# Between two attention layers: the chunk loop reordered across chunks, its PSUM banks laid out anew, and the rotation's sum formed in PSUM

**Trace summary.** One profiled execution on the slowest core, in us unless ns is written; L12 is line 12 of the kernel. 1 busy time (PEld: TensorE's weight loads), 2 busy tenths in 40 slices (PEclk: granted clock), 3 DMA queues, 4 the chain that ended last, 5 costly groups with the idle time before them and its releaser, 6 DMA issues.

```text
span 857.7 us, 10990 instructions
## 1 busy us (share of the span) xinstructions
PE 740.4 (86%) x3796; PEld 337.3 (39%) x3796; DVE 413.4 (48%) x1016; ACT 401.3 (47%) x578; POOL 162.4 (19%) x188
## 2 busy tenths in 40 slices
PE   5987499999985838484869999998999999999996
PEld 2545122222332616152412222232437538548345
DVE  3688233333567585865514333336462572462524
ACT  1243599999773232333459898877212112122110
POOL 0012333222335312020112432323200200000000
PEclk9996599999997887787969999999999999999998
DMA  8201223322200000001344444555000000000000
GB/s 288 81 1 33 53 52 59 53 51 48 49 1 1 1 0 13 0 0 16 61 81 75 79 79 76 83 99 157 1 0 1 0 25 1 0 24 0 24 1 25
DMA packets 31473, 36.36 MB, mean 42 GB/s; under 512 B 7664, under 2 KB 19629, under 8 KB 31261
## 3 DMA queue, kind: packets, MB, share of 16 engines
q1 hardware_dynamic: 31413, 35.60, 20.3%
HBM read 12.74 MB, written 2.10 MB: 17 GB/s over the span
## 4 chain that ended last, share of the span: by engine, by line
PE 67%; DVE 13%; ACT 10%; issue 5%; SPq 3%; DMA 1%; POOL 0%; DVEq 0%; ACTq 0%; POOLq 0%
PE ps L1730 15%; PE ps L1248 13%; PE ps L1231 11%; PE ps L1754 8%; ACT probs L1307 7%; PE ps L1425 3%; PE ps L1412 3%; PE ps L608 2%; PE ps L393 2%; PE ps L609 2%; DVE stats L284 1%; PE ps L685 1%; PE ps L427 1%; PE ps L1740 1%; PE ps L709 1%
## 5 line engine op out<-in xcount | busy, mean ns | idle before, releaser
L1307 ACT ACTIVATE probs<-ps 128x1024 f32<-128x1024 f32 (+3 forms) x384 | 278.8, 837 | 65.2 <-PE ps L1231 63.9
L1231 PE MATMUL ps<-ops_mem 99*128 99x512 bf16 (+3 forms) x768 | 167.6, 337 | 25.8 <-issue 19.0
L1248 PE MATMUL ps<-probs,vstat 128*32 128x512 f32 (+3 forms) x1536 | 166.6, 506 | 6.3 <-DVE raw L1167 3.2
L1730 PE MATMUL ps<-ops_mem,parts_mem 128*128 128x512 f32 x320 | 146.1, 602 | 1.2 <-DVE probs L1782 1.2
L1325 POOL TENSOR_SCALAR_AFFINE_SELECT probs<-probs 128x512 f32<-128x512 f32 x128 | 87.0, 681 | 229.5 <-ACT probs L1307 228.4
L1231 PEld LDWEIGHTS ps<-ops_mem 99*128 99x128 bf16 x768 | 56.1, 99 | 184.2 <-ACT probs L1307 111.1
L1167 DVE COPY raw<-ps 128x512 f32<-128x512 f32 x32 | 22.1, 692 | 170.2 <-PE ps L1248 170.1
L1676 ACT ACTIVATE ops_mem<-ps 128x512 f32<-128x512 f32 x40 | 23.9, 597 | 141.3 <-PE ps L1730 141.3
L1730 PEld LDWEIGHTS ps<-ops_mem,parts_mem 128*128 128x128 f32 x320 | 58.5, 190 | 67.8 <-issue 65.1
L1754 PE MATMUL ps<-parts_mem,probs 128*128 128x256 f32 x320 | 70.5, 380 | 0.0
L1754 PEld LDWEIGHTS ps<-parts_mem,probs 128*128 128x128 f32 x320 | 60.4, 190 | 8.3 <-issue 0.5
(11 more groups left out here) (172 smaller groups left out, 736.1 us busy)
## 6 DMA issues: line engine op xcount, KB each, us to landing
ops_mem<-parts_mem SPq DMA_DIRECT2D x288, 64.0 KB
yT<-in_xT SPq DMA_DIRECT2D x4, 512.0 KB, 7.7
xres<-in_x SPq DMA_DIRECT2D x1, 2048.0 KB, 14.5
ops_mem<-parts_mem SPq DMA_DIRECT2D x48, 32.0 KB
out<-ops_mem SPq DMA_DIRECT2D x3, 512.0 KB, 2.9
rope<-in_rope SPq DMA_DIRECT2D x1, 1024.0 KB, 6.9
parts_mem<-in_wg SPq DMA_DIRECT2D x2, 512.0 KB, 5.0
parts_mem<-in_wu SPq DMA_DIRECT2D x2, 512.0 KB, 6.9
```

Of the source, the lines that this page charges most:

```text
L1231: last = nc.tensor.matmul(ps[:, 2 * (n % 3) + h % 2, 0:CH - lo], kT[0:KDIM, buf, h if kh == GH else 0, kt * P:(kt + 1) * P], qT[0:KDIM, bu ...
L1248: last = nc.tensor.matmul(ps[32 * h:32 * h + 32, av_bank(i, c), lo:CH], vstat[:, i % 2, kt, h if kh == GH else 0, :], probs[:, s % PRING, ...
L1307: nc.scalar.activation(probs[:, s % PRING, 2 * pair:2 * pair + 2, 0:CH - lo], ps[:, 2 * (n % 3):2 * (n % 3) + 2, 0:CH - lo], ACT.Exp, scal ...
L1730: last = nc.tensor.matmul(ps[:, 4 + 2 * (e % 2) + m, :], w, xT[:, kk, :], start=kk == 0, stop=kk == 1)
```

**Old kernel.**

| what | us |
|---|---|
| time, median of 3 | 859.75 |
| the profiled execution: time, and its span | 859.45, 857.7 |
| busy in the span: PE, DVE, ACT, POOL | 740.4, 413.4, 401.3, 162.4 |
| stretch 321 to 356 (35 us): PE, PEld, DVE, ACT, POOL busy | 27.82, 16.90, 21.42, 11.83, 5.71 |
| granted TensorE clock in that stretch | 0.84 |
| one chunk on DVE: sum with the residual / statistics, 4 tiles | 1.2 / 1.4 |
| aggregate and reciprocal root, 316.96 to 320.1 | 3.2 |
| one rotation's two products on DVE / one subtraction / the maximum | 1.41 / 0.69 / 0.68 |
| ACT: a norm of 4 tiles / a rounding to bf16 / a square | 2.07 / 0.59 to 0.62 / 0.69 |
| attention of layer 1: first score product starts | 435.3 |

**Reference program.**

```python
x = _layernorm(x + _L0_attn_ref(x, Wq, bq, Wk, bk, Wv, bv, Wo, bo, alpha))
x = _layernorm(x + _L0_ffn_ref(x, weight, bias))     # rounds x in blocks of 32 to mxfp4, then x @ weight.T + bias
# layer 1, attention
Q = proj(Wq, bq); K = proj(Wk, bk); V = proj(Wv, bv)
Q = Q * cos + _rotate_half(Q) * sin
K = K * cos + _rotate_half(K) * sin
scores = jnp.einsum('bhqd,bhkd->bhqk', Q, K) / scale
attn = softmax(where(causal, scores, -inf))
out = jnp.einsum('bhqk,bhkd->bhqd', attn, V).transpose(0, 2, 1, 3).reshape(B, S, H)
x = _layernorm(x + out @ Wo.T + bo)
x = _layernorm(x + _L1_ffn_ref(x, ...))
```

**Modification.** The main loop on each engine is reordered: in chunk c, VectorE quantises c + 1, sums the attention projection of c + 2, and takes the sum and statistics of the linear layer of c + 1 between the rotations of c. ScalarE applies both norms, in the middle of the roundings. The banks are laid out as two each for the projections and the linear layer (YF), the layer 1 projections (A), the rotation (R) and the transposes (B). A rotation's cosine product is written by VectorE straight into the bank that a one-row product of zeros has opened, and the permutation product is added to it, so that the identity product goes. The lowest parts are subtracted on GpSimd. Squares are taken after the rotation. The bias of the values goes: its product with the output weights is added once to the output bias. The residual's bias of later chunks is added during the attention of layer 0.

```diff
-                        if i in (1, 2) and d == 3:
+                        if 1 <= i <= (NC if layer == 0 else 2) and d == 3:
                             if layer == 0 and i == 1:
                                 loaded(pool, "x")
                                 loaded(pool, "late")
+                            if layer == 1 and i == 1:
+                                pool.wait_ge(s_bo, 1)
                             add_bias(i - 1, layer, first.s_xb)
...
+            YF, A, R, B = 0, 2, 4, 6
...
+                    if 0 < c < NC - 1:
+                        pe.wait_ge(s_summed, FIRST + c + 2)
+                    elif c == NC - 1:
+                        pe.wait_ge(s_ffn_sum, FIRST + c)
...
+                def project(m):
+                    pe.wait_ge(s_yst, FIRST + m + 1)
+                    pe.wait_ge(s_ffn_sum, FIRST + m - 1)
+                    project_y(s_proj)
...
                 def projected(c, n):
                     u = NTL * c + n
                     if n < 2:
-                        pe.wait_ge(s_raw, 2 * c + n + 1)
+                        pe.wait_ge(s_v, 2 * c + n + 1)
                     else:
-                        pe.wait_ge(p.s_sin, u - 1)
-                        pe.wait_ge(p.s_sq, u - 1)
+                        pe.wait_ge(s_turned, u - 1)
                     for kk in range(2):
                         last = nc.tensor.matmul(ps[:, A + n % 2, :], w1qkv[:, kk, n * P:(n + 1) * P],
                                                 xT1[:, kk, :], start=kk == 0, stop=kk == 1)
-                    last.then_inc(p.s_a, 1)
+                    last.then_inc(s_a, 1)
+                    if u >= 2:
+                        pe.wait_ge(s_sq, u - 1)
+                        pe.wait_ge(s_rest, u - 1)
+                    nc.tensor.matmul(ps[:, R + u % 2, :], none[:, 0:P], none[:, :], start=True, stop=False
+                                     ).then_inc(s_begun, 1)
+                def rotate(c, n):
+                    u = NTL * c + n
+                    pe.wait_ge(s_turned, u + 1)
+                    nc.tensor.matmul(ps[:, R + u % 2, :], perm[:, :], u_sin[:, u % 2, :], start=False, stop=True
+                                     ).then_inc(s_rot, 1)
...
                 bank_free(pe)
+                turned_a4(0)
                 quantised(0)
                 for c in range(NC):
                     turned(c)
-                    pe.wait_ge(s_xT1, c + 1)
+                    if c + 2 < NC:
+                        project(c + 2)
                     values(c, 0)
                     values(c, 1)
                     projected(c, 0)
+                    if c + 1 < NC:
+                        turned_a4(c + 1)
                     projected(c, 1)
-                    if c + 2 < NC:
-                        project(c + 2)
+                    rotate(c, 0)
                     if c + 1 < NC:
                         quantised(c + 1)
-                    p.rotate(pe, c, 0, B)
                     projected(c, 2)
-                    p.rotate(pe, c, 1, B)
+                    rotate(c, 1)
                     projected(c, 3)
-                    p.rotate(pe, c, 2, B)
+                    rotate(c, 2)
+                    rotate(c, 3)
                     lengths(c)
-                    p.rotate(pe, c, 3, B)
+                pe.wait_ge(s_wo1, 16)
+                pe.wait_ge(s_ffn_sum, FIRST + NC)
+                for g in range(NG // 2):
+                    last = nc.tensor.matmul(ps[:, YF, 0:C], bv1[:, g, :], wo[:, g, :], start=g == 0, stop=g == 1)
+                last.then_inc(s_bo_ps, 1)
...
-                def square(c, n):
+                def norms(c):
+                    act.wait_ge(s_scale, FIRST + c + 2)
+                    apply_norm(x_of(c), w_ffn, 0).then_inc(s_x2, 1)
+                    if c + 1 < NC:
+                        apply_norm(x_of(c + 1), w_proj, 1).then_inc(s_norm, 1)
+                def keep_hi(c, n):
                     u = NTL * c + n
-                    act.wait_ge(p.s_a, u + 1)
+                    act.wait_ge(s_rot, u + 1)
+                    nc.scalar.copy(part(c, n, 0), ps[:, R + u % 2, :]).then_inc(s_hi, 1)
                     if c > 0:
                         act.wait_ge(s_nps, c)
-                    nc.scalar.activation(sq1[:, n, :], ps[:, A + n % 2, :], ACT.Square, bias=b_qk[1][:, n:n + 1]
-                                         ).then_inc(p.s_sq, 1)
+                    nc.scalar.activation(sq1[:, n, :], ps[:, R + u % 2, :], ACT.Square).then_inc(s_sq, 1)
...
                 turned_back(0)
+                norms(0)
                 for c in range(NC):
-                    act.wait_ge(s_scale, FIRST + c + 2)
-                    apply_norm(x_of(c), w_ffn, 0).then_inc(s_x2, 1)
                     act.wait_ge(s_xt_ps, c + 1)
                     if c > 0:
-                        act.wait_ge(p.s_a, NTL * c)
+                        act.wait_ge(s_a, NTL * c)
                     nc.scalar.copy(xT1, ps[:, B:B + 2, :]).then_inc(s_xT1, 1)
                     for half in range(2):
-                        act.wait_ge(p.s_vps, 2 * c + half + 1)
-                        if c > 0:
-                            act.wait_ge(p.s_v, 2 * c - 1 + half)
-                        nc.scalar.copy(values_raw[:, half, :, :], ps[:, A + half, :].rearrange("p (t n) -> p t n", t=2)
-                                       ).then_inc(s_raw, 1)
-                    square(c, 0)
-                    square(c, 1)
+                        act.wait_ge(s_vps, 2 * c + half + 1)
+                        t0 = c % 2 * CT + 2 * half
+                        nc.scalar.copy(
+                            vres[:, c // 2 * NG:(c // 2 + 1) * NG, t0:t0 + 2, :].rearrange("p g t n -> p t g n"),
+                            ps[:, A + half, :].rearrange("p (t g n) -> p t g n", t=2, g=NG)).then_inc(s_v, 1)
                     if c + 1 < NC:
                         turned_back(c + 1)
-                    p.keep_hi(act, c, 0, B)
-                    square(c, 2)
-                    p.keep_hi(act, c, 1, B)
-                    p.keep_mid(act, c, 0)
-                    square(c, 3)
-                    p.keep_mid(act, c, 1)
-                    p.keep_hi(act, c, 2, B)
-                    p.keep_mid(act, c, 2)
-                    p.keep_hi(act, c, 3, B)
-                    p.keep_mid(act, c, 3)
+                    keep_hi(c, 0)
+                    keep_hi(c, 1)
+                    keep_mid(c, 0)
+                    if c + 1 < NC:
+                        norms(c + 1)
+                    keep_hi(c, 2)
+                    keep_mid(c, 1)
+                    keep_hi(c, 3)
+                    keep_mid(c, 2)
+                    keep_mid(c, 3)
...
+                def keep_lo(c, n):
+                    u = NTL * c + n
+                    pool.wait_ge(s_mid, u + 1)
+                    nc.gpsimd.tensor_tensor(part(c, n, 2), rest[:, u % 2, :], part(c, n, 1), ALU.subtract
+                                            ).then_inc(s_lo, 1)
...
+                with_bias(0)
+                outputs_there(pool)
+                staged(2)
+                for c in range(NC):
+                    if c + 1 < NC:
+                        with_bias(c + 1)
                     if c == 0:
-                        outputs_there(pool)
-                        stage_y(pool, 2, 0, s_proj, s_yst, s_xb)
-                    for half in range(2):
-                        pool.wait_ge(s_raw, 2 * c + half + 1)
-                        t0 = c % 2 * CT + 2 * half
-                        dst = vres[:, c // 2 * NG:(c // 2 + 1) * NG, t0:t0 + 2, :]
-                        for t in range(2):
-                            last = nc.gpsimd.tensor_tensor(
-                                dst[:, :, t, :], values_raw[:, half, t, :].rearrange("p (g n) -> p g n", g=NG),
-                                b_v[1][:, :].rearrange("p (g n) -> p g n", g=NG), ALU.add)
-                        last.then_inc(p.s_v, 1)
+                        staged(3)
+                    for n in range(NTL):
+                        keep_lo(c, n)
...
                 def rotated(c, n):
                     u = NTL * c + n
-                    dve.wait_ge(p.s_sq, u + 1)
+                    dve.wait_ge(s_a, u + 1)
+                    dve.wait_ge(s_begun, u + 1)
+                    for o, r in ((ps[:, R + u % 2, :], 0), (u_sin[:, u % 2, :], 1)):
+                        last = vec.scalar_tensor_tensor(out=o, in0=ps[:, A + n % 2, :], scalar=b_qk[1][:, n:n + 1],
+                                                        in1=rope[:, r, c % 2 * CH:(c % 2 + 1) * CH],
+                                                        op0=ALU.add, op1=ALU.mult)
+                    last.then_inc(s_turned, 1)
+                def less_hi(c, n):
+                    u = NTL * c + n
+                    dve.wait_ge(s_hi, u + 1)
                     if u >= 2:
-                        dve.wait_ge(p.s_b, u - 1)
```

(121 more changed lines are left out.)

26 lines of the change are left out of this document (10 added, 16 removed).

**After the run.** The kernel now needs 2.7% less time.

The changed kernel takes 837.59 us (median of 4, 833.44 to 839.44) against 859.88 us in the same rounds: a ratio of 0.9731, with an interval of 0.97 to 0.9761. That is 22.3 us less. The profiled execution has a span of 837.4 us against 857.7; that of the change was the slowest of its four (839.44 us).

What follows compares the result with a forecast made beforehand. VectorE was to set the pace between the attention layers: three 31 us periods from 281.5 to 374.5, then about 25.5, ending near 399 instead of 429; less 3 us for late TensorE, 27 us gained: 833 us, range 824 to 843.

Steps and rivals of the forecast that it cites:

- VectorE sets the pace: 26.6 us of work and 4.5 us of waiting, 31 us a chunk: Between the attention layers: 31 us a chunk instead of about 43, 43 and 36; waiting laid on two ScalarE norms, about 4.1 us.
- The second chunk's quantisation starts two norms after the scale, at 281.5 us: Between the layers: the second chunk's quantisation starts a little later, at 277.4 plus twice 2.1, or 281.5 us.
- The last chunk shrinks from 27 to 25.5 us, because four identity products of 0.86 us go: Last chunk: 27 us become about 25.5, four identity products saved against bank-opening zeros and slower GpSimd subtractions; section ends near 399.
- 3 us off for TensorE arriving late with a chunk's projections: Section between the layers: 3 us taken off the gain for TensorE's late projections, leaving 27 us gained.
- The attention that follows shifts as a whole: Layer 1's attention: moves with the section's 27 us gain, since its head copies wait for the same parts.
- The slower outcome that the forecast named: Between the layers: in-order queues lock, chunks still take 43 us, second ScalarE norm adds 2 us in three; about 862 us; slower 0.05.

**Why the prediction held for the section, and which of its steps missed.**

**The main cause of the 22.3 us: the order of the lists.** Before the change a chunk's sums, statistics and norms stood behind its predecessor's rotations, and TensorE's output projection stood between its query projections and the rotations; from one quantisation to the next took 42.8 and 43.5 us. VectorE's timeline before shows the end of a chunk, the last subtraction and then the next chunk's sum (start, us, instruction, in brackets the idle time before it and what ended it):

```profile
310.97 0.69 DVE L631 TENSOR_TENSOR parts_mem<-probs,parts_mem 128x512 bf16<-128x512 f32 x1 [0.68 <-ACT parts_mem L620]
311.58 1.22 DVE L277 TENSOR_TENSOR ops_mem<-ps,xres 128x1024 f32<-128x1024 f32 x1
```

and the chain of waits before has the projection (L393) between the query projections (L1425) and the next steps to the first rotation (L608):

```profile
288.36 3.43 PE ps L1425 x8
291.80 3.45 PE ps L393 x16
...
297.85 0.86 PE ps L608 x2
```

The change puts them beside other engines' work, and the period is 31.7 us; TensorE's 37.0 us of waiting for the norms of the three later chunks are gone. With the sums and norms moved back to the chunk's end the period grew to 35.6 us and the kernel to 848.5 us; with the output projection moved back it grew to 35.2 us and the kernel to 846.9 us; with these two and the rotation's identity product back it was 38.6 us, and the kernel took 854.7 us, only 7.0 us less than the kernel before on the same chip, so some 15 of the 22.3 us were gone. The two moves were not undone together without the identity product, which alone was worth 4.3 us. The rest of the gain belongs to what stayed in that run, among it the banks, the squares taken after the rotation, the early transposes of the quantised chunk, the lowest parts on GpSimd. These were not separated.

**VectorE sets the pace: 26.6 us of work and 4.5 us of waiting, 31 us a chunk.** The pace and the work held: 31.7 and 31.8 us, 5.1 of them waiting. The reason given for the waiting missed, and that its size came out so near is luck. The forecast laid it on the two norms on ScalarE, 4.1 us, which stand ahead of the third and fourth rounding. ScalarE's timeline of the second chunk after the change shows the norms (L317) and the third rounding (L1466):

```profile
335.17 4.04 ACT L317 ACTIVATE xres<-ops_mem,norm_small 128x256 f32<-128x256 f32 x8 [3.14 <-DVEq L1573]
...
340.08 0.58 ACT L1466 CAST parts_mem<-ps 128x512 bf16<-128x512 f32 x1 [0.88 <-PE ps L1408]
```

The norms were done at 339.21, and ScalarE then stood idle 0.88 us until TensorE's permutation product came; that product took 2.02 us at a granted clock of 0.56. VectorE's 5.1 us were 2.86 for the squares that follow the first and third rounding, 1.00 for GpSimd's subtraction, which takes 1.15 us where VectorE's took 0.69, 0.84 for the zeros that open a bank, and 0.40 in two short waits. With the norms moved to the chunk's end VectorE still waited 5.4 us among the rotations. Of the work, one 0.17 us step of the reciprocal root was not foreseen at the 1.1 us that it took in each of the first three chunks.

**The second chunk's quantisation starts two norms after the scale, at 281.5 us.** Held: it was forecast 11.5 us after the last output of layer 0's attention and came 11.5 us after it.

**The last chunk shrinks from 27 to 25.5 us, because four identity products of 0.86 us go.** Missed: it took 26.6 us (375.3 to 401.9), and with the products put back it took not more but 23.8 us, in a trace with a granted TensorE clock of 1.00 there against 0.87. The difference lies in the transposes and value projections at the chunk's start, 7.4 us after the change and 4.8 with the products back; the rest of the chunk is 19.2 and 19.0 us. So in the last chunk no saving by their removal shows. Putting them back cost 4.3 us in all, not the 13.8 us of sixteen products, and about 2 us of it stood in each of the first two periods, where the forecast counted none.

**3 us off for TensorE arriving late with a chunk's projections.** The size came, by several terms, and so in part by luck. Without these 3 us the section from the last output to the last part was forecast to gain 30 us, and it gained 26.3: the first two periods were 0.7 and 0.8 us longer than forecast, and the stretch from the third quantisation to the last part took 57.7 us instead of 55.5. In the second chunk VectorE begins its first rotation, at 323.86 us, straight after the statistics, without a wait for TensorE. In the third it waits 2.63 us for TensorE before the second rotation, at 356.95, and the chain of waits after runs there through TensorE, the second query projection (L1394) and the zeros that open its bank (L1401):

```profile
353.68 2.63 PE ps L1394 x4
356.31 0.54 PE ps L1401
```

But the third chunk's list has one sum with statistics less, 2.6 us, which three equal periods of 31 us left in, so that the two errors cancel and this period too came out near 31.8 us. TensorE's granted clock was 0.75 around that wait (352 to 357), and its second query projection took 2.79 us. In the run with an extra reduction early on GpSimd, whose code from the third quantisation to the last part is the same, the clock there was 1.00, the projection took 1.94 us, the wait 1.55, and the whole stretch 54.7 us.

**The attention that follows shifts as a whole: the step that failed and cost most.** The forecast was 27 us, and the time gave 22.3, while the section itself, from the last output to the last part, gave 26.3. Of this 4.9 us were given back between the last part and the first score product, which were 6.3 us apart before and 11.2 us after; the forecast had put nothing there. The change had moved the lowest parts to GpSimd, which now works until 401.94 us; the guard's reduction, also on GpSimd, starts only at 407.56. In the two traces, the instruction that sets GpSimd up for it (duration ns min/median/max, first and last start us) stands as follows, before:

```profile
L1017 POOLq MODIFY_POOL_CONFIG  x2: 11/11/11, 413.0 to 413.1; - x2
L1017 POOL PARTITION_ALL_REDUCE guard<-guard x1: 374/374/374, 429.6 to 429.6; - x1
```

and after:

```profile
L967 POOLq MODIFY_POOL_CONFIG  x2: 11/11/11, 401.9 to 401.9; - x2
L967 POOL PARTITION_ALL_REDUCE guard<-guard x1: 370/370/370, 407.6 to 407.6; - x1
```

Before, GpSimd had done its last addition at 413.1 and was set up while it waited 16.5 us for VectorE; after, the same set-up began at 401.9 and stood bare. With the last chunk's four subtractions back on VectorE, so that GpSimd was idle ahead of the reduction again, it started 0.9 us after the last part, and the kernel took 832.5 us. The Trainium skill, "GPSIMD Engine Reference", section "Instruction dispatch", puts about 6 us, measured as 5.95, on the first call to a freshly loaded kernel of GpSimd, with no instruction of its own in the profile. The 5.62 us here agree in size; and with an extra reduction 127 us earlier the later one still paid 5.72 us, as if the ordinary instructions in between made it a first call again.

The slower outcome that the forecast named, 862 us by queues that lock so that a chunk still takes 43 us, did not occur.

The attention itself and what follows it took 422.4 us from the first score product before, 424.3 after, and 420.9 to 424.3 in the six variants of the change; nothing of that is put down to the change.

**What to carry to other kernels.**

Where no engine is full, write down each engine's list for one period, find the list that can be the period, and put the other engines' steps where that list has other work: here moving the sums and norms alone was worth 11.0 us, the TensorE work removed 4.3. When work goes to an engine that was idle, look at what that engine does next: an idle engine may have been doing a set-up for free, and a move that frees four steps of 0.69 us on VectorE can cost 5 us at a join. Read a reordering by its period in the trace, which was 31.7 to 32.0 us in the three kernels that share the order of the change, rather than by the whole time alone. And when a sum comes out, look whether each wait ended where it was said to: here 5.1 us of waiting agreed with 4.5, for another reason.

**What the runs showed of the hardware that was not expected.**

**GpSimd pays for a change of kind, in both directions.** Ahead of the guard's reduction over partitions the profile has 5.6 to 5.8 us of "issue" in the six kernels in which GpSimd works up to it, and 5.90 us ahead of the extra one. Ahead of the first addition after the guard's reduction, in layer 1's attention, it has 7.6 us after the change, 7.9 before it and 6.8 to 7.5 in the six variants. Masks run on GpSimd between the two; that they are not the cause is seen in the kernel before, where an addition in layer 0's attention (at 127.00 us) and the second one in layer 1's (at 484.03) follow masks without a wait. Where GpSimd waits for another engine anyway, as in the kernel before, the price of the reduction is hidden.

**A tiny VectorE step was held by GpSimd.** The timeline after, both engines:

```profile
300.32 1.15 POOL L1517 TENSOR_TENSOR parts_mem<-probs,parts_mem 128x512 bf16<-128x512 f32 x1 [5.97 <-ACT parts_mem L1474]
300.39 1.11 DVE L258 TENSOR_TENSOR norm_small<-norm_small 128x8 f32<-128x8 f32 x1
301.53 0.17 DVE L259 SCALAR_TENSOR_TENSOR norm_small<-norm_small 128x8 f32<-128x8 f32 x1
```

A step of 0.17 us with two operands in SBUF took 1.11 us and ended with GpSimd's subtraction; at 332.20 the same again, 1.08 us beside a subtraction from 332.10, and at 364.12, 1.15 us beside one from 364.09. VectorE's subtractions with one operand in PSUM kept their 0.69 us beside GpSimd (399.38 to 400.07, beside 399.42 to 400.57). The Trainium skill, "SBUF — State Buffer", section "Who interferes with whom", says that a VectorE instruction with two inputs in SBUF contends with a GpSimd instruction that reads SBUF. The trace agrees, with these numbers.

**A product after a pause at half the clock.** In the windows view after, 337 to 340 us (us, busy of PE, PEld, DVE, ACT, POOL with counts, granted clock, DMA share, GB/s), and the chain's rows for the permutation product at two places:

```profile
337.00:340.00 3.00, 2.54 (x4) 0.99 (x5) 1.73 (x3) 2.21 (x5) 0.00 (x0) 0.56 0.00 0
```

```profile
325.31 1.14 PE ps L1408 x2
...
338.04 2.02 PE ps L1408 x2
```

TensorE had stood idle 5.35 us, until 0.58 us ahead of the second; there the granted clock was 0.56, close to the lower of the two levels, 1.2 GHz, and the product took 2.02 instead of 1.14 us. In the first chunk the same product took 2.02 us as well (at 306.26, granted clock 0.50). So the first product after TensorE's wait for VectorE in the second half of a chunk took 0.9 us more; it lies on the chain, and VectorE's longest wait of the chunk, 1.74 us, stands behind it.
